# Which cores jump far, when the late filler is issued, and how the last output leaves

**Profile.** The page is one execution under the profiler, slowest core; times in us unless marked ns, Lnnn a source line. Parts: engine busy times, 40 slices in busy tenths (PEclk is TensorE's granted clock), DMA queues, the critical chain, the costliest instruction groups (busy, mean ns, idle before and its releaser), DMA issues.

```text
span 1698.9 us, 25938 instructions; the slowest of 8 cores (1695.6 to 1698.9 us)
## 1 busy us (share of the span) xinstructions
PE 1649.3 (97%) x9504; PEld 847.1 (50%) x9504; DVE 996.4 (59%) x1391; ACT 603.5 (36%) x703; POOL 114.2 (7%) x165
## 2 busy tenths in 40 slices
PE   3999999999999999999899999999999999999998
PEld 1555555555555555555444545555555554444444
DVE  4735555555555555556646688888888886142211
ACT  1534444433333433334410445555555552000000
POOL 0000000000000000000051011110000000000000
PEclk9999999999999999999999999999999999999999
DMA  9624111140111310031483665555555565996720
GB/s 232 219 55 83 26 26 21 18 75 14 26 26 30 71 26 14 13 75 26 114 209 69 217 101 100 100 100 100 99 100 99 101 102 95 192 220 136 179 50 32
DMA packets 39347, 152.37 MB, mean 90 GB/s; under 512 B 4912, under 2 KB 4912, under 8 KB 33712
## 3 DMA queue, kind: packets, MB, share of 16 engines
q0 software_dynamic: 22608, 103.29, 34.8%
q1 hardware_dynamic: 16608, 47.33, 8.4%
HBM read 239.21 MB, written 14.68 MB: 149 GB/s over the span
## 4 chain that ended last, share of the span: by engine, by line
PE 92%; DVE 3%; issue 3%; ACT 1%; DMA 1%; SPq 1%; DVEq 0%; ACTq 0%
PE PS L1038 30%; PE PS L1205 26%; PE PS L1247 16%; PE PS L1114 5%; PE PS L1138 4%; PE PS L1080 4%; PE PS L1097 4%; DVE SM L619 2%; PE PS L1170 1%; PE PS L992 1%; ACT AR L895 1%; DMA AR<-x 1%; SPq L1324 0%; PE PS L1082 0%; PE PS L1055 0%
## 5 line engine op out<-in xcount | busy, mean ns | idle before, releaser
L1038 PE MATMUL PS<-AR 128*128 128x512 bf16 (+1 forms) x2560 | 580.7, 375 | 6.5 <-ACT AR L874 5.0
L1205 PE MATMUL PS<-AR 128*128 128x448 bf16 x2352 | 445.2, 352 | 1.5 <-DVE AR L840 1.2
L1038 PEld LDWEIGHTS PS<-AR 128*128 128x128 bf16 x2560 | 241.3, 98 | 256.0 <-issue 16.1
L1205 PEld LDWEIGHTS PS<-AR 128*128 128x128 bf16 x2352 | 230.0, 98 | 216.7 <-issue 2.3
L895 ACT ACTIVATE AR<-PS,SM 128x2048 bf16<-128x2048 f32 (+6 forms) x112 | 184.5, 1647 | 314.6 <-DVE SM L619 314.6
L619 DVE TENSOR_REDUCE SM<-PS 128x1 f32<-128x2048 f32 (+6 forms) x112 | 211.7, 1891 | 99.7 <-PE PS L1082 95.4
L1247 PE MATMUL PS<-AR 128*128 128x512 bf16 x1232 | 266.1, 379 | 0.0
L647 DVE COPY AR<-PS 128x1024 bf16<-128x1024 bf16 x224 | 132.1, 590 | 152.6 <-PE PS L1097 152.1
L1247 PEld LDWEIGHTS PS<-AR 128*128 128x128 bf16 x1232 | 120.5, 98 | 145.3
L947 ACT ACTIVATE AR<-AR,SM 128x2048 bf16<-128x2048 bf16 x82 | 159.2, 1991 | 0.0
L1097 PEld LDWEIGHTS PS<-IDT,AR 128*128 128x128 bf16 x1456 | 99.1, 98 | 57.5 <-issue 11.1
(11 more groups left out here) (71 smaller groups left out, 1090.9 us busy)
## 6 DMA issues: line engine op xcount, KB each, us to landing
AR<-wgp POOLq DMA_DIRECT2D x44, 512.0 KB, 6.8
AR<-wup POOLq DMA_DIRECT2D x44, 512.0 KB, 6.7
AR<-x SPq DMA_DIRECT2D x16, 1024.0 KB, 7.0
AR<-wdp POOLq DMA_DIRECT2D x8, 1408.0 KB, 29.8
AR<-wvp POOLq DMA_DIRECT2D x16, 512.0 KB, 9.4
AR<-wkp POOLq DMA_DIRECT2D x16, 512.0 KB, 5.0
AR<-wqp POOLq DMA_DIRECT2D x16, 512.0 KB, 5.4
AR<-wop POOLq DMA_DIRECT2D x4, 2048.0 KB, 13.8
```

The source lines that it names most:

```text
L1038: mm = t.matmul(out, lhs, rhs, start=(c == 0), stop=(c == NCH - 1))
L1205: mm = t.matmul(ring(j)[:, 0:r.hw], w[:, c * 128:(c + 1) * 128], h[:, c, :], start=(c == 0), stop=(c == 7))
```

**Timings so far.**

| what | value |
|---|---|
| time, median of 3 runs | 1700.75 us (1700.59 to 1700.95) |
| profiled execution, time | 1700.49 us |
| span of its slowest core (page) | 1698.9 us |
| spans of the even cores 0, 2, 4, 6 | 1697.7, 1696.2, 1695.6, 1697.0 us |
| spans of the odd cores 1, 3, 5, 7 | 1698.0, 1698.9, 1698.9, 1697.7 us |
| granted TensorE clock, all cores | 0.995 to 0.998 |
| TensorE busy, slowest core (page) | 1649.3 us, 97% |
| TensorE busy in 100 to 600 us, core 0 (even) | 469.6 of 500 us |
| TensorE busy in 740 to 880 us, core 3 (odd) | 128.0 of 140 us |
| TensorE busy in 0 to 50 us, core 0 / core 3 | 24.5 / 22.2 us |
| busy share of the 16 DMA engines in 10 to 40 us, core 3 | 0.96 to 1.03 |

**Computes.**

```python
x = x + attn(layernorm(x))     # x is (4, 2048, 2048), 16 heads of 128, causal
x = x + ffn(layernorm(x))

# attn: Q, K = (X @ W.T + b) * 128**-0.25; V = X @ Wv.T + bv
scores = jnp.where(causal, Q @ K.T, -inf)
out = softmax(scores) @ V                       # then out @ Wo.T + bo
# ffn: int32 weights, 5632 hidden
W = (wq - 128.0) * scale[:, None]
y = (silu(x @ Wgate.T) * (x @ Wup.T)) @ Wdown.T
```

**Modification.** Four things. The core test is turned round: the odd cores now take the `If` body, which stands right behind the test, and the even cores the `Else` body, for all five engines. The filler of the odd cores' heads 13, 14 and 15 is no longer dealt evenly over the positions of a head (two for each slot) but by weights (`spread`); head 15 may use 17 positions as before. The last output tile of the down projection is computed, scaled, added and stored as two halves of 256 columns. On the even cores the second group's `pe_av` comes between the scores and the filler (`av_late` False), and in `act_share` the copies of early finished projections go ahead of the exponentials or between the first and the second of them (the code is shared, so the odd cores, with one exponential for each slot, get the copies that end within the first 8 matmuls of a slot ahead of it). The wait for all `av_ev` before the output projection moves to the first matmul that needs heads 14 and 15.

```diff
@@ -137,14 +139,25 @@
                 npos = 2 * self.ns + 3
             units = [(f, piece) for f in fs for piece in range(self.cut)]
-            for pos in range(npos):
+            share = self.spread.get(h, [1] * npos)
+            cuts = [int(len(units) * sum(share[:pos]) / sum(share) + 1e-6) for pos in range(len(share) + 1)]
+            for pos in range(len(share)):
                 k = h * self.ns + pos // 2
-                out[k][pos % 2] += units[pos * len(units) // npos:(pos + 1) * len(units) // npos]
+                out[k][pos % 2] += units[cuts[pos]:cuts[pos + 1]]
         return out
...
         return (s - 2) * len(self.outs) + self.outs.index(name) + 1
+
+    def first_ends(self, k):
+
+        out, n = [], 0
+        for f, piece in self.fb[k][0]:
+            n += NCH // self.cut
+            if piece == self.cut - 1 and n <= 8 and f[0] != "o":
+                out.append(f)
+        return out
     def ends(self, k, pos):
@@ -154,19 +167,24 @@
          qt=[[8, 6], [7, 5, 1], [4, 3, 2, 0]], groups=[[6, 7, 8], [3, 4, 5], [0, 1, 2]], av_slot=[3, 4, 4],
+         av_late=[True, False, True],
          vshare=[2, 2, 2, 2, 1, 3, 2, 2, 2, 3, 2, 2, 2, 0, 0],
              [("v", 0, 7), ("q", 0, 0), ("q", 0, 1), ("k", 0, 2), ("q", 0, 2), ("v", 0, 8)]],
-         hw=384, dparts=[0, 8, 18, 31, 44], cut=2),
+         hw=384, dparts=[0, 8, 18, 31, 44], cut=2, spread={}),
     Role(first=9, no=7, nt=16, kw=512, qw=448,
          qt=[[6], [5], [4], [3], [2], [1], [0]], groups=[[3, 4, 5, 6], [0, 1, 2]], av_slot=[7, 8],
+         av_late=[True, True],
          vshare=[4, 3, 3, 3, 3, 4, 4, 4, 4, 4, 4, 4, 4, 0, 0],
...
              [("v", 0, 14), ("k", 0, 3), ("q", 0, 1), ("v", 0, 15)]],
-         hw=448, dparts=[0, 12, 22, 33, 44], cut=4),
+         hw=448, dparts=[0, 12, 22, 33, 44], cut=4,
+         spread={13: [.5, 1., 1., 1.1, 2.2, 1.2, 2., 1.2, 1.9, 1.2, 1.8, 1.2, 1.4, .9],
+                 14: [.5, 1., 1., 1.1, 2.2, 1.2, 2., 1.2, 1.9, 1.2, 1.8, 1.2, 1.4, .9],
+                 15: [.5, 1., 1., 1.1, 2.2, 1.3, 2.2, 1.3, 2.1, 1.3, 2., 1.3, 1.8, 1.2, 1., 1.1, .8]}),
 ]
@@ -454,8 +472,14 @@
                     load_sd(s, m, dm + 2)
+            i = (nd - 1) % nx
+            for half in range(2):
+                c0 = 256 * half
+                s.wait_ge(d_ev, nd + half)
+                s.dma_start(out=y_out.ap()[(r.no - 1) * 128:r.own, 1536 + c0:1536 + c0 + 256],
+                            in_=m.xs[i][:, c0:c0 + 256]).then_inc(yst[i], 16)
             for i in range(nx):
-                s.wait_ge(yst[i], 16 * len(range(i, nd, nx)))
+                s.wait_ge(yst[i], 16 * (len(range(i, nd, nx)) + (i == (nd - 1) % nx)))
@@ -784,6 +808,19 @@
+        def dve_d_half(v, r, m, half):
+            n = 4 * r.no - 1
+            dm = n // r.no
+            c0 = 256 * half
+            ps = ring(jm(r, 2 * NSL - 1, "M2") + 1 + n + half)[:, c0:c0 + 256]
+            x = m.xs[n % len(m.xs)][:, c0:c0 + 256]
+            v.wait_ge(d_mm, n + half + 1)
+            v.wait_ge(sdl[dm % 2], 16 * (dm // 2 + 1))
+            v.tensor_tensor(ps, ps, m.sd[dm % 2][:, c0:c0 + 256], ALU.mult).then_inc(d_sc, 1)
+            v.wait_ge(d_sc, n + half + 1)
+            v.wait_ge(xsl[n % len(m.xs)], 16 * (n // len(m.xs) + 1))
+            v.tensor_tensor(x, x, ps, ALU.add).then_inc(d_ev, 1)
+
         def dve_share(v, r, m):
@@ -895,6 +934,9 @@
                 c0 += w
+                if i == 0:
+                    for f in between:
+                        act_proj(a, r, m, f)
@@ -918,12 +960,17 @@
             a.wait_ge(c_bv, 16)
             for k in range(r.nslot + 2):
+                for h, g in r.avs(k, False):
+                    act_av(a, r, m, h, g)
+                early = r.first_ends(k)
+                middle = [f for f in r.ends(k, 0) if f[0] != "o" and f not in early]
+                for f in early:
+                    act_proj(a, r, m, f)
                 if k < r.nslot:
-                    act_exp(a, r, m, k)
-                for f in r.ends(k, 0) + r.ends(k, 1):
-                    if f[0] != "o":
-                        act_proj(a, r, m, f)
-                for h, g in r.avs(k):
+                    act_exp(a, r, m, k, middle)
+                for f in ([] if k < r.nslot else middle) + [f for f in r.ends(k, 1) if f[0] != "o"]:
+                    act_proj(a, r, m, f)
+                for h, g in r.avs(k, True):
                     act_av(a, r, m, h, g)
             a.activation(sm(42), sm(40), AF.Sqrt, bias=sm(40))
@@ -1134,6 +1181,8 @@
             for c in range(c1, NCH):
+                if n == 0 and c == OH:
+                    t.wait_ge(av_ev, len(r.avn))
                 c0 = c * r.own + tt * 128
@@ -1230,6 +1279,22 @@
             pe_product(t, r, s, "M2", w.s52[:, 1024:2048], b11)
+
+        def pe_d_half(t, r, m, half):
+
+            n = 4 * r.no - 1
+            dm, tt = n // r.no, n % r.no
+            j = jm(r, 2 * NSL - 1, "M2") + 1 + n + half
+            c0 = 256 * half
+            pe_bank_wait(t, r, j)
+            for p in range(4):
+                t.wait_ge(wd_cv, 4 * dm + p + 1)
+                k0, k1 = r.dparts[p], r.dparts[p + 1]
+                for k in range(k0, k1):
+                    w0 = (k - k0) * 512 + c0
+                    mm = t.matmul(ring(j)[:, c0:c0 + 256], m.a[k][:, tt * 128:(tt + 1) * 128],
+                                  m.wd[dm % 2][p][:, w0:w0 + 256], start=(k == 0), stop=(k == NHT - 1))
+            mm.then_inc(d_mm, 1)
@@ -1282,13 +1347,14 @@
                 if k < r.nslot:
                     pe_s(t, r, m, k)
+                for h, g in r.avs(k, False):
+                    pe_av(t, r, m, h, g)
                 for part in range(2):
                     pe_fill(t, r, m, r.fb[k][part])
                     if 1 <= k <= r.nslot and part < len(r.t_parts(k - 1)):
                         pe_tr(t, r, m, k - 1, part)
-                for h, g in r.avs(k):
+                for h, g in r.avs(k, True):
                     pe_av(t, r, m, h, g)
-            t.wait_ge(av_ev, len(r.avn))
             t.wait_ge(s_ex, r.tb[r.nslot])
             t.wait_ge(p_ev, r.ncopy)
@@ -1311,9 +1377,11 @@
                     pe_d_part(t, r, m, n, p)
-            for n in range(early, 4 * r.no):
+            for n in range(early, 4 * r.no - 1):
                 for p in range(4):
                     pe_d_part(t, r, m, n, p)
+            for half in range(2):
+                pe_d_half(t, r, m, half)
@@ -1321,35 +1389,35 @@
             load_x(s, first, 0)
             s.dma_start(out=IDT.ap(), in_=id_in.ap()).then_inc(c_id, 16)
             load_x(s, first, 1)
-            with s.If(s.partition_id() % 2 == 0):
+            with s.If(s.partition_id() % 2 == 1):
+                sp_share(s, ROLES[1], last)
+            with s.Else():
                 sp_share(s, ROLES[0], first)
-            with s.Else():
-                sp_share(s, ROLES[1], last)
         def pool_program(g):
             load_wv(g, first, 0)
-            with g.If(g.partition_id() % 2 == 0):
+            with g.If(g.partition_id() % 2 == 1):
+                pool_share(g, ROLES[1], last)
...
```

More of the change, by code:

```diff
@@ L39 @@
     av_slot: list
+    av_late: list
     vshare: list
@@ L44 @@
     cut: int
+    spread: dict
     def __post_init__(self):
@@ L75, in __post_init__ @@
         for k in range(self.nslot + 2):
-            for f in self.avs(k):
+            for f in self.avs(k, False) + self.avs(k, True):
                 self.avn[f] = len(self.avn)
@@ L114, in t_parts, with avs @@
         return parts
-    def avs(self, k):
+    def avs(self, k, late):
         out = []
@@ L120, in avs @@
             h, r = divmod(k - s, self.ns)
-            if r == 0 and 0 <= h < H:
+            if r == 0 and 0 <= h < H and self.av_late[g] == late:
                 out.append((h, g))
@@ L446, in sp_share @@
                 load_x1(s, r, m, n)
-            for n in range(nd):
+            for n in range(nd - 1):
                 dm, tt = n // r.no, n % r.no
@@ L852, in dve_share @@
                 dve_shift_wd(v, r, m, 0, p)
-            for n in range(4 * r.no):
+            for n in range(4 * r.no - 1):
                 dve_d(v, r, m, n)
@@ L857, in dve_share @@
                     dve_shift_wd(v, r, m, dm + 1, (tt + 1) // 2 if tt == 5 else tt - 1)
+            for half in range(2):
+                dve_d_half(v, r, m, half)
         def act_std(a, i):
@@ L888, in act_proj, with act_exp @@
                 a.activation(m.vt[h % 2][:, part * 512:(part + 1) * 512], src, AF.Identity).then_inc(pj_ev, 1)
-        def act_exp(a, r, m, k):
+        def act_exp(a, r, m, k, between):
             a.wait_ge(s_mx, r.tb[k + 1])
@@ L1323, in sp_program @@
             load_x(s, first, 1)
-            with s.If(s.partition_id() % 2 == 0):
+            with s.If(s.partition_id() % 2 == 1):
+                sp_share(s, ROLES[1], last)
+            with s.Else():
                 sp_share(s, ROLES[0], first)
-            with s.Else():
```

(25 more changed lines are left out.)

**Predicted.** TensorE was taken to bound both level roles, the shorter gain setting the time. Odd cores: -3 +3 -6 -0.7 -1 = -7.7 us from 1700.75; even about -16; so odd cores set 1693.0 us, range 1687 to 1699.

**Effect.** New time over old: 1.0028, so close to no change.

| kernel | median | against the kernel before, ratio and 95% interval |
|---|---|---|
| before | 1701.03 us | |
| changed | 1706.1 us | 1.0028 [1.0019, 1.0036] |

A forecast was written before the change was run, and what follows sets the result against it.

The forecast's parts named there:

- filler moved to where TensorE idles gives 5 to 7 us: Odd cores' last heads: TensorE idles 12 us between 740 and 880; weights move filler to slots with too little, summed as -6.
- Start, predicted -3 for the odd cores: Kernel start: the 7.2 us later VectorE start is the far jump, which changes sides; odd cores gain 2 to 4 us.
- End, predicted +3: Kernel end: some 3 us behind the even cores' last store is the jump, which changes sides; odd +3, even -3.
- Last tile in halves, predicted -0.7: Last output tile: halving it takes about 0.35 us from each of its two VectorE steps.
- the moved wait, -1: The moved wait gives the odd cores 1 us.
- Even cores, predicted about -16: Even cores, 100 to 600 us: moved copies and filler behind one group's product attack ScalarE waits; 12 to 20 us back.
- The way to a slower kernel that it named: Even cores take the late start in full (+7), reordering gives nothing as copies delay exponentials; about 1703 us; chance of slower 0.06.

**Why the prediction was wrong.**

The forecast was 1693.0 us, range 1687 to 1699; measured were 1706.1 us.

**The main cause.** The odd cores set the time, and two parts of the change each cost them about 5 us. The filler weights thin out the first, widest slot of heads 13 to 15: TensorE idles about 2 us there, and on most odd cores the granted clock then falls to 0.50 for 3.4 us, up to three times on a core. The weights alone, put into the kernel before, made it 1706.56 us (ratio 1.0036). The turned core test makes the odd cores' SyncE jump over the other role's code behind the last store, 2.65 us, and the last store, now in halves, lands later too; at the start it gives back nothing that shows in the mean. With both undone the kernel took 1696.06 us (0.9969), with the turned test left in 1702.1 and with the weights left in 1702.2. In the kernel before, the turned test alone cost only 2 us.

**The step that failed: filler moved to where TensorE idles gives 5 to 7 us.** The prediction read 12 us of idle time off the busy columns and moved filler there. It asked where filler was missing and not what would stand in for it at the place it left. There the second batch of transposes waits for a copy that VectorE makes only behind 2.29 us of row maxima; with 4 filler matmuls in the slot instead of 12 that wait grows to 2.0 us. In the last heads TensorE waited 11.9 us with the weights and 10.5 with the filler dealt evenly in the otherwise changed kernel, and on the core where the clock did not fall heads 13 to 15 took 128.1 us against 127.2, so the move was no gain even before the clock. Then the clock: a head with a half-clock stretch took 41.0 us, one without 39.3, on different cores of one execution. Head 15 lost 1.3 us on the core where the clock did not fall (49.6 against 48.3 with even filler). With only the first slot of the head thin it took 48.2 us without a fall, so this loss comes from the weights of the later slots; it was not traced further. Predicted -6, measured +5.1 on core 3.

The clock was not in the sum at all, though the kernel before showed a mean of 0.74 on core 3 and 0.66 on core 0 in stretches of its first 50 us, next to idle time. The Trainium skill, "TensorE: Matmul & The Clock Gate", Part 1, describes a gate that sets the array's clock to 1.2 or 2.4 GHz by how busy it has lately been, and whose timing does not follow the kernel's start. This case's trace fits that: the same gap made the clock fall on cores 3 and 5 in all three heads, on core 7 in two, and on core 1 in none. Core 1 ended at 1694.8 us and core 3 at 1704.4; 5.1 us of the difference lie in these heads, 3.4 at the start and 1.2 at the end.

**Start, predicted -3 for the odd cores: 0.** The late first instruction was indeed the jump: in the kernel before, VectorE of core 3 has its branch at 3.92 us and its first instruction at 12.66, now at 3.69 and 3.82, so it began 8.8 us earlier. The statistics of its first four x tiles also began 4.1 to 6.4 us earlier, but those of the fifth did not. Of the chain of waits at the start of core 3 in the changed kernel (start us, us, what):

```profile
12.90 0.06 issue
13.01 22.02 DMA AR<-x
35.12 1.88 DVE BNS L618 x3
```

The load of the fifth tile was issued at 13.0 us instead of 20.4, and it took 22 us instead of 15: the statistics of that tile began at 35.5 us before and at 35.1 now. The DMA engines are full there, as the prediction said; it still credited 2 to 4 us of the head start. In the profiled executions the odd cores' first scores come at 123.4 to 125.7 us in the four kernels with the core test as before and at 120.7 to 127.3 in the four with it turned: means of 124.5 and 124.6. The means hide a spread. With the turned test put alone into the kernel before they came 1.2 us earlier, with the turned test and even filler in the changed kernel 1.7 us later than with the old test and even filler, in one profiled execution each. The clock may have a part in it: before 100 us the odd cores spent on average 6.8 us at a granted clock of 0.50 with the old test and 10.0 us with the turned one.

**End, predicted +3: mechanism right, size too small.** From the last add to the end of the span core 3 measured +4.5 us. SyncE's own jump was read well from the even cores: it takes 2.65 us on core 3. Not foreseen was that the last store also lands later when the test is turned and the last tile is stored in halves: SyncE waited 3.4 us for it, and 1.1 us with the old test. Why it lands later was not isolated. In the kernel before, with the store whole, the turned test alone added 2.7 us at the end, and 2.0 us to the time. The Trainium skill, "Runtime: NRT & Kernel Launch", section "Instruction fetch mechanics", says that a taken branch whose target is not in the fetched pages has to wait for a DMA to bring it. The trace agrees: on core 3 of the changed kernel SyncE's branch stands at 1701.54 us and its next instruction at 1704.19, and there are six packets of the instruction queues in the last 15 us where the jump is taken, none in the last 11 us where it is not.

**Last tile in halves, predicted -0.7, and the moved wait, -1: right.** With the weights and the turned test undone, the last matmul's end to the end of the span went from 4.3 to 3.3 us, for 0.1 us more in matmuls: 0.5 us in VectorE's two steps, the rest in the store. Head 15 went from 49.4 to 48.1; a wait of 1.1 us ahead of the output projection is gone there.

**Missing: a gain of 3.0 us in heads 0 to 12 of the odd cores.** A steady head went from 49.3 to 49.0 us in every kernel with the new order of ScalarE's copies and in none without it, and the copies that go ahead of the exponentials are the only part of the change inside these heads; the order was not tried by itself. The prediction counted the copy order for the even cores alone.

**Even cores, predicted about -16: the mechanism right, the term half of what it was.** Of the 29 us of waiting for ScalarE's copies 1.4 are left, and core 0's span from the first head to the output projection fell by 34.8 us, where 12 to 20 were expected; where the part beyond the waits came from was not traced. Their late start cost the even cores 1.1 us (first scores at a mean of 90.5 us against 89.4). None of it could show, since the even cores were already no longer than the odd ones; the prediction saw that the smaller gain decides. The way to a slower kernel that it named, 1703 us by even cores that gain nothing, comes near the measured time but is not what happened.

**What to carry to other kernels.**

Filler that covers a wait at one place is not free to be moved to another: before moving it, look up what the engine would wait for there, and put the price of a clock fall (here 1.6 to 1.7 us each) beside the idle time. On a program whose slowest of two roles counts, cost every part of a change on that role first; 35 us on the other were worth nothing here. Look at both ends of a branch: a body that jumps late at the start may end earlier, and a start that is bound by loads may give no time back.

**What the runs showed of the hardware that was not expected.**

- The granted clock fell to 0.50 for 3.4 us right behind a gap of about 2 us between stretches in which TensorE was fully busy (1.37 of 3.40 us busy in the stretch with the gap). In the kernel before, the same slot had 3.08 of 3.40 us busy (747.6 to 751.0 on core 3), and the clock stayed at 1.00.
- The same instructions with the same gap drew the half clock on some cores and not on others. In the changed kernel heads 13 to 15 took 128.1 us on core 1 and 133.2 us on core 3 of one execution; with even filler and the old core test the spans of all odd cores lay within 2.2 us.
- The odd cores spent 6.8 to 13.7 us of their first 100 us at a granted clock of 0.50 in the four kernels with the turned core test (mean 10.0) and 3.4 to 10.2 us in the four with the old one (mean 6.8).
- A jump over the other role's code put VectorE's first instruction at 12.7 to 13.0 us instead of 3.8 to 5.4 us (cores 3 and 0, both kernels). At the end a jump of SyncE took 2.65 us. With the last tile stored in halves the odd cores' span ended 5.1 to 7.1 us behind the last add where the jump was taken, and 2.1 us where it was not; with the last tile stored whole 5.3 and 2.6 us.
